# A hand-written order for five engines, written anew with a place for every single step

### Which function is being tuned?

```python
x = x + _L0_conv_ref(_gn(x), kernel)          # group norm, 3x3 conv, relu
t = _to_tokens(x)                             # 3136 tokens of 64 channels an image
t = t + _L1_attn_ref(_ln_t(t), Wk, bk, Wq, bq, Wv, bv, Wr, br)
t = t + _L1_ffn_ref(_ln_t(t), Wg, bg, W1, b1, W2, b2)

# attention, per image:   K = softmax of the keys over the 3136 positions
#                         Q = softmax of the queries over the 8 channels of a head
#                         context = K V^T,  out = Wr (context^T Q) + br
# experts:                gate_logits = xf @ Wg + bg ; the two best of 8 experts
for e in range(E):
    h = gelu(xf @ W1[e] + b1[e])
    out = out + w_dense[:, e:e + 1] * (h @ W2[e] + b2[e])
```

### What does the change do?

SPAN becomes 161.51, and the two tables hold a slot of its own for every place of every step on every engine, so that steps of one kind no longer stand at equal distances and the steps of a block no longer at equal shares of it. All lists come out in a different order. Beside the tables:

- the convolution runs in eight batches of 7 image rows (392 tokens) in place of seven of 8 rows;
- ScalarE writes `conv_y` in the order j, p, so that yt reads 64 elements in one piece, and reads PSUM at every 49th element for it;
- the two products of rt go into one bank and are one step;
- in the first two blocks b_xt waits for the copy of the transposed block before it.

```diff
-SPAN = 366.1
+SPAN = 161.51
 BATCHES = tuple((b,) for b in range(NB))
+CONV_BATCHES = tuple((b,) for b in range(CB))
...
-    ("cv", BATCHES, 0, dict(pe=(152.3, 23.91), act=(158.1, 23.4))),
...
+    ("cv", CONV_BATCHES, 0, dict(
+        pe=(61.3, 71.13, 77.13, 99.41, 108.23, 112.56, 137, 146.53,),
+        act=(67.32, 84.47, 84.92, 111.95, 119.57, 120.01, 154.49, 156.06,))),
...
-                steps.append((BLOCK_AT[i] + at[engine] * (BLOCK_AT[i + 1] - BLOCK_AT[i]), len(steps), name, (i,), 0))
+                steps.append((at[engine][i], len(steps), name, (i,), 0))
     for name, args, behind, at in STEPS:
         if engine in at:
-            first, distance = at[engine]
-            for k, a in enumerate(args):
-                slot = first + distance * k
+            assert len(at[engine]) == len(args), name
+            for slot, a in zip(at[engine], args):
...
-                    act.activation(conv_y[:, BL * b:BL * b + BL], src[:, 0:BL], ACT.Relu) \
+                    turned_to = conv_y[:, :].rearrange("k (j p) -> k j p", p=64)[:, :, CROWS * HW // J * b:CROWS * HW // J * (b + 1)]
+                    act.activation(turned_to, src[:, 0:CBL].rearrange("k (p j) -> k j p", j=J), ACT.Relu) \
...
-                        r0, dx = ROWS * b + t // 3, t % 3
+                        r0, dx = CROWS * b + t // 3, t % 3
...
-                            ins = pe.matmul(dst[64 * i:64 * i + 64, 0:BL], conv_w[:, t, :],
-                                            xpad[:, i, r0:r0 + ROWS, dx:dx + HW], start=(t == 0), stop=(t == 5))
+                            ins = pe.matmul(dst[64 * i:64 * i + 64, 0:CBL], conv_w[:, t, :],
+                                            xpad[:, i, r0:r0 + CROWS, dx:dx + HW], start=(t == 0), stop=(t == 5))
...
-                    cols = conv_y[:, :].rearrange("k (p j) -> k j p", j=J)
+                    cols = conv_y[:, :].rearrange("k (j p) -> k j p", p=64)
...
-                    ins = pe.matmul(dst[:, 0:CLASSES], (ones if a[0] == 0 else before)[:, :], cnt[:, :],
-                                    start=True, stop=True)
+                    pe.matmul(dst[:, 0:CLASSES], ones[:, :], cnt[:, :], start=True, stop=True)
+                    ins = pe.matmul(dst[:, 128:128 + CLASSES], before[:, :], cnt[:, :], start=True, stop=True)
...
+                    if isinstance(q4, int) and q4 == 0 and i < 2:
+                        pe.wait_ge(*blocks_done("xt_free", (q4, i), 1, 1))
```

More of the change, by code:

```diff
@@ L105 @@
[L105 to L110, removed]
-    ("kt", BATCHES, 1, dict(pe=(153.6, 2.7), act=(161.4, 1.59))),
-    ("ksum", ((),), 1, dict(dve=(165, 2.8))),
-    ("cx", BATCHES, 1, dict(pe=(160.6, 2.01), dve=(166.3, 1.12))),
@@ L132 @@
-    ("gate_b", ((),), 1, dict(dve=(350.5, 3.09))),
-    ("route_b", ((),), 1, dict(dve=(350.8, 4.84))),
-    ("route_c", ((),), 1, dict(dve=(350.8, 1.05))),
-    ("route_d", ((),), 1, dict(dve=(387.1, 1.76))),
-    ("queue_a", ((),), 1, dict(dve=(402, 1.12))),
-    ("qt", ((),), 1, dict(pe=(421.4, 3.1))),
-    ("queue_b", ((),), 1, dict(dve=(424.4, 2.13))),
-    ("ids", ((),), 1, dict(pool=(302.2, 7.89))),
-    ("sorted", ((),), 1, dict(pool=(375.5, 0.06))),
-    ("sc", tuple((j,) for j in range(J)), 1, dict(pool=(394.8, 2.88))),
-)
@@ L144 @@
[L144 to L146 removed]
+    ("clear", tuple((k,) for k in range(OPENED)), 0, dict(
+        sp=(0, 26.8, 112, 115.44, 115.86, 116.28, 116.7, 117.12, 132.68, 138.69, 153.88, 154.3, 154.72,))),
+    ("tx", GROUPS_OF_ROWS, 0, dict(
+        pe=(10.13, 13.32, 17.71, 19.86, 20.2, 21.8, 25.29, 26.29, 30.74, 33.91, 34.36, 36.07, 37.12, 38.72,),
+        act=(10.86, 14.09, 18.36, 21.07, 23.65, 25.26, 25.93, 33.2, 33.69, 35.97, 36.46, 37.31, 38.99, 39.48,))),
@@ new lines @@
+    ("raw_free", ((0, 0), (0, 1), (1, 0), (1, 1)), 0, dict(
+        sp=(20.5, 25.93, 26.82, 31.64,))),
+    ("stats", tuple((i, k) for i in range(2) for k in range(4)), 0, dict(
+        dve=(26.76, 32.54, 34.78, 41, 41.49, 44.46, 46.9, 47.53,))),
+    ("gs", ((),), 0, dict(
+        pe=(48.95,),
+        act=(57.69,),
+        dve=(51.04,))),
+    ("gs_end", ((),), 0, dict(
+        dve=(51.49,))),
+    ("norm", tuple((r,) for r in range(4)), 0, dict(
+        act=(54.55, 60.24, 78.33, 91.66,))),
@@ new lines @@
+    ("qs", BATCHES, 1, dict(
+        dve=(60.54, 62.71, 64.44, 66.18, 67.92, 70.88, 72.38,))),
+    ("kmax", ((),), 1, dict(
+        dve=(62.45,))),
+    ("exp", ((0,), (1,)), 1, dict(
+        act=(62.52, 74.05,))),
+    ("kt", BATCHES, 1, dict(
+        pe=(67.11, 67.56, 68.01, 68.45, 83.22, 85.93, 87.27,),
+        act=(67.88, 68.43, 70.11, 71, 85.37, 87.13, 87.7,))),
+    ("ksum", ((),), 1, dict(
+        dve=(78.52,))),
+    ("cx", BATCHES, 1, dict(
+        pe=(68.9, 69.79, 84.15, 85.04, 86.38, 88.16, 89.05,),
+        dve=(73.75, 80.14, 84.16, 86.82, 87.21, 89.05, 91.17,))),
@@ new lines @@
+    ("ln_m", tuple((1, b) for b in range(NB)), 1, dict(
+        dve=(95.59, 96.13, 97.77, 101.05, 102.13, 108.46, 110.92,))),
+    ("ln_x", tuple((1, b) for b in range(NB)), 1, dict(
+        dve=(97.23, 99.98, 100.52, 102.67, 103.74, 109.13, 112,))),
+    ("ln_sq", tuple((1, b) for b in range(NB)), 1, dict(
+        act=(97.11, 100.11, 102.26, 107.26, 108.59, 110.3, 113,))),
+    ("ln_v", tuple((1, b) for b in range(NB)), 1, dict(
+        dve=(99.44, 101.59, 103.2, 107.92, 109.67, 111.46, 113.67,))),
@@ new lines @@
+    ("gate_a", ((),), 1, dict(
+        dve=(134.86,))),
+    ("gate_e", ((),), 1, dict(
+        act=(144.6,))),
+    ("route_a", ((),), 1, dict(
+        dve=(143.91,))),
+    ("rt", ((),), 1, dict(
+        pe=(151.56,))),
+    ("gate_b", ((),), 1, dict(
+        dve=(149.97,))),
+    ("route_b", ((),), 1, dict(
+        dve=(153.77,))),
+    ("route_c", ((),), 1, dict(
+        dve=(156.01,))),
+    ("route_d", ((),), 2, dict(
+        dve=(2.48,))),
+    ("queue_a", ((),), 2, dict(
+        dve=(14.11,))),
```

142 lines of the change are left out of this document (96 added, 46 removed).

### What did one profiled run look like?

The page is one execution under the profiler, slowest core; times in us unless marked ns, Lnnn a source line. Parts: engine busy times, 40 slices in busy tenths (PEclk is TensorE's granted clock), DMA queues, the critical chain, the costliest instruction groups (busy, mean ns, idle before and its releaser), DMA issues. The chain is left out here.

```text
span 3491.0 us, 60486 instructions
## 1 busy us (share of the span) xinstructions
PE 2975.2 (85%) x16878; PEld 1612.7 (46%) x16878; DVE 2231.3 (64%) x5060; ACT 1878.1 (54%) x3186; POOL 1867.5 (53%) x1837
## 2 busy tenths in 40 slices
PE   3787787989998988989898989999898977569996
PEld 2554555554544454544545544545445444123342
DVE  3677778686958576766768586767677676323232
ACT  2424243365645656565646556555656544448885
POOL 0006244264655647373746556473737465767777
PEclk9988787899999999999999899999999998889998
...
GB/s 226 84 23 112 83 73 102 58 114 72 150 68 140 80 126 83 106 107 91 128 59 150 69 137 77 121 89 97 116 94 110 65 93 54 77 96 132 129 111 62
DMA packets 406812, 345.90 MB, mean 99 GB/s; under 512 B 258190, under 2 KB 347029, under 8 KB 400657
## 3 DMA queue, kind: packets, MB, share of 16 engines
...
## 5 line engine op out<-in xcount | busy, mean ns | idle before, releaser
L640 POOL DMA_INDIRECT rows<-R,place_at x784 | 802.9, 1024 | 573.8 <-issue 515.0
L646 POOL DMA_INDIRECT out<-o_sb,xb x624 | 660.9, 1059 | 714.2 <-DVE o_sb L1478 409.6
L794 ACT ACTIVATE h_sb<-psum,w2b 128x512 f32<-128x512 f32 x624 | 394.2, 683 | 333.0 <-PE psum L978 329.1
L890 PE MATMUL psum<-xpad,conv_w 128*64 128x448 f32 x2688 | 540.4, 553 | 10.0 <-ACT xpad L723 7.5
L978 PE MATMUL psum<-xts,w1b 64*128 64x512 f32 x1248 | 386.6, 693 | 58.1 <-issue 30.4
L987 PE MATMUL psum<-h_sb,w2b 128*64 128x512 f32 x1248 | 355.7, 650 | 48.9 <-ACT h_sb L794 48.4
L890 PEld LDWEIGHTS psum<-xpad,conv_w 128*64 128x64 f32 x2688 | 189.1, 139 | 324.0 <-issue 311.4
L646 POOL DMA_INDIRECT out<-o_sb,xpad x272 | 269.4, 990 | 100.4 <-issue 82.8
L757 ACT ACTIVATE conv_y<-psum 128x448 f32<-128x448 f32 x112 | 60.5, 541 | 362.2 <-PE psum L890 362.2
L913 PE MATMUL psum<-WT,conv_y 128*112 128x256 f32 x896 | 233.8, 393 | 11.8 <-DVE QT L1401 6.5
L622 POOL TENSOR_TENSOR QT<-QT,q_sum 112x512 f32<-112x512 f32 x112 | 120.6, 1083 | 228.0 <-DVE q_sum L1426 226.6
...
## 6 DMA issues: line engine op xcount, KB each, us to landing
...
```

Source lines behind the costliest of these rows:

```text
L640: pool.indirect_dma_start(rows[:, :], bass.IndirectOffsetOnAxis(ap=place_at[:, j:j + 1], axis=0), R[:, j, :], None) \
L646: pool.indirect_dma_start(out_rows, bass.IndirectOffsetOnAxis(ap=block_rows[:, t, COL_ID:COL_ID + 1].bitcast(U32), axis=0), tokens[:, t, : ...
L794: act.activation(h_sb[:, e, q, :], psum[:, HB0 + e, :], ACT.Gelu, bias=w2b[:, i, e, 2 * C + q:2 * C + q + 1]).then_inc(S["h_ready"], 1)
L890: ins = pe.matmul(dst[64 * i:64 * i + 64, 0:BL], conv_w[:, t, :], xpad[:, i, r0:r0 + ROWS, dx:dx + HW], start=(t == 0), stop=(t == 5))
```

### How fast was the old version?

| | |
|---|---|
| median of 3 runs | 3497.23 us |
| profiled execution, its own time | 3493.38 us |
| its span in the trace | 3491.0 us |
| TensorE busy | 2975.2 us (85%) |
| VectorE busy | 2231.3 us (64%) |
| ScalarE busy | 1878.1 us (54%) |
| GpSimd busy | 1867.5 us (53%) |
| granted clock of TensorE, mean | 0.919 |

### What did the forecast say?

The prediction took a ring through GpSimd, TensorE and VectorE to bound the kernel. Savings of 92 (twelve turns of 7.7), 6 and 27 made 125 us, so the profiled 3493.4 would become 3368, range 3268 to 3450.

### Did it help?

The edit saved 4.9% of the run time.

The changed kernel takes 3326.8 us (median of four runs, 3312 to 3332), the kernel before 3498.6 in the same comparison: a ratio of 0.951, 95% interval 0.947 to 0.955. The forecast was 3368 with a range of 3268 to 3450. The time lies in the range, 41 us under the forecast, and the gain of 172 is over a third larger than the 125 worked out.

The account below looks back on a forecast made before the run.

Parts of the forecast that it names:

- The ring: Closed chain over GpSimd, TensorE and VectorE said to set each steady turn: 181.9 us in place of 189.6.
- Leg 1: GpSimd from the first row scatter (sc) to the end of its multiplication qn 6: 101.6 us, up by 8.8.
- Leg 2: TensorE from qb 6 to the last lg: 40.1 us, being 35.6 of work and 4.5 for waits, down by 10.4.
- Leg 3: VectorE's routing from the last lg to the next turn's first sc: 40.2 us, down by 6.0.
- so qn 6 counts: TensorE gets qb 0 to 6 almost in a row, so GpSimd's qn 6, not qn 2, ends Leg 1: 101.6 us.
- TensorE would stand about 5 us at qb 6: Check from TensorE's side: 173.1 us of work plus 3.59 at the loop's turn don't reach the turn's 181.9.
- TensorE waits longest for something other than qn: Sign against the prediction: TensorE's longest wait should be for GpSimd's qn, 3 to 8 us at the last qb.
- GpSimd without a gap: Sign for the profile after: GpSimd never idle from sc start to qn 6; idle time there makes the prediction wrong.
- the second rival: A new wait through VectorE's cx, b_yt 6 and GpSimd's b_sc 6 eats 5 of 7.7 us: about 3440, chance 0.14.
- The rival with the half clock: Waiting at qb 6 leaves TensorE at 1.2 GHz; Leg 2 loses up to 18 us, run about 3556, chance 0.07.
- the 2.72 falls where the loop over turns begins anew and stays: VectorE's wait of 2.72 us in Leg 3, at the loop's restart, was taken to remain unchanged.
- The turns without blocks: Early turns with no GpSimd in their ring, 150.4 us each: 6 saved in some four and a half, 27 in all.

### Why was the prediction right, and which of its steps were off?

**The ring** was the right view. Legs 1, 2 and 3 were lengthened one at a time, by 7.8, 4.7 and 9.4, and the turn grew by 8.1, 4.9 and 9.4 each time; 6.4 us of dearer work outside the ring (the yt loads) lengthened it by 1.8. The turn was forecast at 181.9 and came to 180.3 in the ten turns, 181.0 in the eight. The saving was mis-sized more than the turn: 7.7 was counted from one turn of 189.6, and the ten turns' mean before was 191.4, so 11.1 a turn were saved.

**Leg 1** was right as a number (101.6, measured 102.4) and wrong in its step "so qn 6 counts". The step to follow from a busy GpSimd was the nearest engine that waits for it. That is VectorE at q_sum 2, ahead of any qb, and the two runs with b_sc moved show it. The text's "TensorE would stand about 5 us at qb 6" was 1.45 there and 6.94 at kt 6; the check behind it took TensorE's work as unchanged at 173.1, and it fell to 161.9. By the signs it had set itself, "TensorE waits longest for something other than qn" came out against it, and so did "GpSimd without a gap": it has 1.18 ahead of b_sc 6. This is the place that the second rival named, VectorE's cx and what stands behind it; only, the wait took the place of idle time and ate nothing.

**Leg 2** was forecast at 35.6 of work and 4.5 of waits. It measured 35.5: the work, to a tenth, and next to no waits. The 4.5 was the mis-sized term. TensorE's wait, which I thought would cost clock behind it, is short, and the ten turns' granted clock is 0.95, where it was 0.94. The rival with the half clock didn't come; its loss of 18 was too large in any case, since 24 us at half the clock lose 12. Against the kernel before the leg fell by more than the 10.4 forecast, from a mean of 53.2 and not 50.6.

**Leg 3** was forecast at 40.2 and measured 43.1 in the loop, 38.3 in turns written out. The step that failed is "the 2.72 falls where the loop over turns begins anew and stays": it became 4.51 and 1.71. And b_yt 9's "half a us of new waits" is 3.06. These are the terms of one turn, whose leg 3 is 45.1; over the eight turns the two stalls put down to "issue" are 4.25 and 1.0 on average. Errors of 4.6 too much in leg 2 and 2.9 too little in leg 3 nearly cancelled, beside 0.8 too little in leg 1; the forecast turn was nearer than its terms.

**The turns without blocks** were the largest miss: 6 each, measured 11 to 12. I take one turn apart, 412.93 to 563.33 before and 374.20 to 513.10 after, each from its first sc. Kmax and the first out after, VectorE, answering to the earlier trace rows:

```profile
421.65 0.16 DVE L1510 TENSOR_REDUCE kred<-kst 128x1 f32<-128x7 f32 x1
...
446.49 0.69 DVE L1548 SCALAR_TENSOR_TENSOR R<-psum,bkr,x_tok 128x448 f32<-128x448 f32 x1
```

From kmax to the first out it is 24.8 in place of 29.8: 5.0, where I had 3.8. From there to the last lg it is 36.6 in place of 41.0: 4.4, where I had 2. From the last lg to the next sc it is 30.0 in place of 32.5, where I had nothing, though I had counted that same stretch in the steady turns. Ahead of kmax 0.4 were lost. My reason for the 2, a higher clock under xg and lg, holds. The rows answer to the earlier trace rows: from the first xg to the last lg before, the same after, and of that the part at the lower level:

```profile
512.00:530.75 18.75, 18.75 (x86) 17.61 (x88) 4.64 (x12) 7.60 (x21) 0.00 (x0) 0.51 0.01 1
```

```profile
466.66:483.01 16.35, 16.08 (x86) 15.16 (x88) 4.55 (x12) 7.59 (x21) 0.00 (x0) 0.63 0.09 36
472.00:483.50 11.50, 11.50 (x51) 10.80 (x52) 1.67 (x7) 3.12 (x9) 0.00 (x0) 0.50 0.01 2
```

The same work takes 2.4 less at a granted clock of 0.63 in place of 0.51; only in the later part is the clock at its lower level (1.2 GHz), where before it was there nearly from the first xg. The other 2.0 lie between the first out and the first xg, where I had nothing. I also gave these turns four and a half and not five: they saved 57.3 in all.

**The smaller edits** were costed at nothing, and two runs bear that out within some 20 us. The bound on ScalarE held: its Relu in strides takes 494 for 392 columns (L850), where the one in one piece took 541 for 448, 473 in proportion. So 8 x 494 - 7 x 541 is 0.17 us a turn, near the lower end of 0 to 0.75. The rule that I had weighed, of the Trainium skill's "SBUF — State Buffer", section "Door 1: The DMA port swizzle", speaks of matmuls that reach PSUM in pieces; for ScalarE's reads the price here is 4%, and no run has a matmul that does it. The copies' 648 beside 541, which I had read as agreeing with it, are no matmuls either. What remains open is what the new storage makes possible: in the new list VectorE's ln_x writes over the first columns of the convolution's output before the last yt has read its own, which the old storage doesn't allow, since there each yt reads columns from all over. The new order with the old storage would therefore be a race, and it wasn't tried.

**The tail** became 4.6 longer, 4.3 of it behind its first block (9.4 from its output layer to the next, 5.1 before), where TensorE waits 2.7 for a block's rows. I forecast nothing for it and looked no further.
